# A convolutional attention layer on one core: a third score bank, the softmax total in SBUF, scores four tiles ahead

## The chip, the cores and the metric

One core of one Trainium2 chip. The metric is the device time of one execution in microseconds (us); of several runs the median is given. Shares and single instructions come from one execution that the hardware profiler took.

## The reference

For each of 8 images with 512 channels and 64 x 64 = 4096 pixels, attention over the pixels in 64 latent channels, then attention over 256 concepts, each with a residual addition:

```python
th = conv1x1(feature_map, w_theta); ph = conv1x1(feature_map, w_phi); g = conv1x1(feature_map, w_g)
lat = casual_attention(th, ph, g)                 # softmax over 4096 keys
sa_out = gamma_sa * conv1x1(lat, w_o) + feature_map
enc = conv1x1(sa_out, w_theta)
lat2 = casual_attention(enc, phi_c, phi_c)        # softmax over 256 concepts
out = gamma_moca * conv1x1(lat2, w_o) + sa_out
```

All inputs and outputs are float32.

## The kernel before

The program is written engine by engine with semaphores; each engine runs its own instructions in the order of the text. For an image b, `project` makes queries, keys and values for 8 blocks of 512 pixels, and `attend(b, j)` then runs the attention of query block j. During `attend` of image b the concept attention of image b-1 (`concept_step`) and the output of image b-2 (`output_step`) run beside it, so images 0 and 1 have less of this side work, and two tails follow the last image. The argument `side` (0, 1 or 2) says how much of it there is.

A block has 32 steps, one for each tile of 128 keys. In step t TensorE (lines 1099 to 1141) does

- one search matmul (L935) for a coming block: raw scores of which VectorE takes the row maximum (L748), in two banks `max_bank`. The maxima are needed before the block starts. The list of them is `search_plan` (L34): with `EARLY = 10` the last ten steps search already for the block after next; in the first block of an image the first 22 steps hold 32 searches, and the last two blocks have fewer or none;
- the score of tile t + 3 (`LEAD = 3`): two matmuls, high and low part (L1000, L1002), into `score_bank[t % 2]`. It waits until ACT has taken the exponential (L613) of the tile that had the bank before (L1110);
- after every eighth step (7, 15, 23, 31) the eight value products of the last eight tiles (L1125), fp32, which accumulate in `sum_bank`.

```python
pe.wait_ge(probs_ready, n + LEAD - 1)
```

ACT writes each exponential into one of `NE = 16` slots of `probs`. For the softmax's denominator every tile of `probs` is also added up: GpSimd adds the tiles with t % 4 != 3 into `pool_total` in SBUF (L496, L500), VectorE those with t % 4 == 3 into `total_bank`, a PSUM bank (L794 adds tiles 3 and 7, then L798 one tile each), two steps behind (`ADD_LAG = 2`, L877). VectorE merges both into `total` (L806) at the block's end. A slot is written again when its value product and its addition are done (L605 to L612).

```python
nc.vector.tensor_tensor(total_bank[:, :], total_bank[:, :], probs[:, t % NE, :], ALU.add)
```

The end of a block reaches into the next one: ACT copies half of the sums out of `sum_bank` (L594) ahead of the exponential of tile 2 (`LEAD - 1`, L648), VectorE adds the other half at step 3 (`DVE_FOLD`, L813), TensorE turns sums and total at step 5 (`PE_TURN`, L1013 and L1017), VectorE normalizes at step 7 (`DVE_TURN`, L820 to L826). Value products at step 7 wait for the folding, and the next block's first GpSimd addition waits for the merge.

The side work has fixed steps, in dictionaries at lines 1183 to 1193: for example `ACT_CONCEPT = {4: "lat", 11: "enc", 18: "shift", 22: "probs", 25: "sums"}`. On VectorE the residual additions of the output (L855) come at steps 27, 29, 30 and 31, and the output's matmuls (L1069, L1071) at 26, 27, 29 and 30 use two banks in turn, so the last but one and the last wait for the first and second residual addition.

PSUM has eight banks, all in use: two for scores, two for the search, one for sums, one for VectorE's total, two for the side work. In `project`, the scores' banks hold the projections and the first search of a block uses `max_bank`, `sum_bank` and `total_bank`.

SP issues all loads and stores. Among them, once the negated maxima are ready (L760, at step 22), it stores them and loads them back as the next block's shift row (L316, L319), which the first score of the next block needs at step 29 (L1108).

## Time and profile before

| what | value |
| --- | --- |
| time, median of 3 runs | 3684.81 us (3679.67 to 3689.23) |
| the profiled execution's own time | 3685.01 us |
| its span, first to last instruction | 3683.2 us |
| mean granted TensorE clock, share of full speed | 0.975 |
| PE busy | 3420.5 us, 93% |
| DVE (VectorE) busy | 2327.1 us, 63% |
| ACT (ScalarE) busy | 1778.4 us, 48% |
| POOL (GpSimd) busy | 2287.0 us, 62% |

PE is TensorE's matmul, PEld its weight load, which overlaps the matmuls. Busy time of PE is counted from modelled ends of pipelined matmuls, so neighbours overlap and a busy PE is not PE at its peak. In a group's row the mean length of one instruction stands behind the busy time, and behind the bar the engine's idle time just before these instructions with what ended it. In a timeline's row the start comes first, then the length; "x2" means two instructions of the same kind in a row, and a bracket gives idle time before it and its releaser.

### The profile page before, as it was taken

How to read it: one execution, taken by the hardware profiler on the slowest of the kernel's cores; microseconds unless marked ns; L12 is line 12 of the kernel's file. 1: busy time of each engine (PE TensorE's matmuls, PEld its weight loads, DVE VectorE, ACT ScalarE, POOL GpSimd, SP SyncE). 2: the span in 40 equal slices, each digit the busy share in tenths (PEclk: the TensorE clock that was granted, in tenths of full speed). 3: DMA queues.
4: the chain of work that ended last, by engine and by line, in shares of the span. 5: the costliest groups of instructions: out<-in, count | busy, mean ns of one | idle time of the engine just before them, and what ended most of it. 6: DMA issues, size and time to landing. Idle time of an engine off the chain costs nothing.

```text
span 3683.2 us, 57744 instructions
## 1 busy us (share of the span) xinstructions
PE 3420.5 (93%) x14568; PEld 1990.7 (54%) x14568; DVE 2327.1 (63%) x3752; ACT 1778.4 (48%) x3017; POOL 2287.0 (62%) x1732
## 2 busy tenths in 40 slices
PE   6999999998999989999899989999899999999974
PEld 5555555556555465554655556555555556555532
DVE  6766476655676466774767737666477765777543
ACT  4444454455455454454544445444454455444531
POOL 2677556673677736776467755767557775667732
PEclk9999999999999999999999999999999999999986
DMA  4000210004222242222322223222232223222278
GB/s 137 11 13 9 79 44 21 20 11 126 57 70 78 75 127 78 75 73 63 120 74 76 75 78 103 78 76 75 95 106 70 72 75 103 69 75 77 68 226 278
DMA packets 252709, 298.04 MB, mean 81 GB/s; under 512 B 116496, under 2 KB 117008, under 8 KB 252432
## 3 DMA queue, kind: packets, MB, share of 16 engines
q1 hardware_dynamic: 252432, 294.94, 26.8%
q8 instruction: 102, 1.67, 0.2%
q14 instruction: 175, 1.43, 0.1%
HBM read 185.71 MB, written 84.00 MB: 73 GB/s over the span
## 4 chain that ended last, share of the span: by engine, by line
PE 71%; DVE 12%; issue 9%; ACT 3%; POOL 2%; DMA 2%; DVEq 1%; ACTq 0%; SPq 0%; POOLq 0%
PE sum_bank L1125 21%; PE score_bank L1000 12%; PE max_bank L935 9%; PE score_bank L1002 9%; DVE tile_max L748 5%; PE score_bank L965 5%; PE side_bank L965 3%; PE side_bank L1054 3%; ACT probs L613 2%; DVE resid L855 2%; DVE total_bank L798 2%; PE side_bank L953 1%; POOL pool_total L496 1%; PE max_bank L928 1%; PE side_bank L1017 1%
## 5 line engine op out<-in xcount | busy, mean ns | idle before, releaser
L500 POOL TENSOR_TENSOR pool_total<-pool_total,probs 128x512 f32<-128x512 f32 x1408 | 1809.5, 1285 | 599.6 <-ACT probs L613 489.6
L748 DVE TENSOR_REDUCE tile_max<-max_bank 128x1 f32<-128x512 f32 (+1 forms) x1920 | 1291.7, 687 | 770.9 <-PE max_bank L935 731.3
L613 ACT ACTIVATE probs<-score_bank 128x512 f32<-128x512 f32 x2048 | 1200.0, 598 | 1028.4 <-PE score_bank L1002 960.9
L1125 PE MATMUL sum_bank<-probs,values 128*64 128x512 f32 x4096 | 935.4, 598 | 0.0
L1000 PE MATMUL score_bank<-queries,keys_high 128*128 (+1 forms) x2048 | 876.5, 428 | 44.8 <-ACT probs L613 32.3
L1002 PE MATMUL score_bank<-queries_shift,keys_low 128*128 128x512 f32 x2048 | 815.2, 398 | 0.0
L935 PE MATMUL max_bank<-keys_high,search_q 128*128 128x512 f32 x1792 | 789.8, 441 | 22.0 <-DVE tile_max L748 17.9
L1000 PEld LDWEIGHTS score_bank<-queries,keys_high 128*128 128x128 f32 x2048 | 390.1, 190 | 313.4 <-ACT probs L613 206.7
L1125 PEld LDWEIGHTS sum_bank<-probs,values 128*64 128x64 f32 x4096 | 271.4, 136 | 530.4 <-issue 491.1
L935 PEld LDWEIGHTS max_bank<-keys_high,search_q 128*128 128x128 f32 x1792 | 338.8, 189 | 300.3 <-issue 133.4
L1002 PEld LDWEIGHTS score_bank<-queries_shift,keys_low 128*128 128x128 f32 x2048 | 390.9, 191 | 69.7 <-issue 6.7
L479 POOL TENSOR_TENSOR x_low<-x_in,x_high 128x1024 fp32r<-128x1024 f32 x64 | 153.6, 2401 | 376.8 <-PE side_bank L965 368.4
L798 DVE TENSOR_TENSOR total_bank<-total_bank,probs 128x512 f32<-128x512 f32 x384 | 265.6, 692 | 92.7 <-ACT probs L613 92.6
L496 POOL TENSOR_TENSOR pool_total<-probs 128x512 f32<-128x512 f32 x64 | 81.3, 1270 | 287.9 <-DVE total L806 215.7
L594 ACT ACTIVATE sums_t<-sum_bank 64x512 f32<-64x512 f32 x64 | 38.0, 594 | 291.2 <-PE sum_bank L1125 264.9
L587 ACT ACTIVATE x_high<-x_in 128x2048 fp32r<-128x2048 f32 x62 | 118.5, 1912 | 72.9 <-DMA x_in<-in_x 72.9
L855 DVE TENSOR_TENSOR resid<-resid,side_bank 128x512 f32<-128x512 f32 x192 | 129.8, 677 | 13.8 <-PE side_bank L1071 13.8
L626 ACT ACTIVATE cqueries_shift<-side_bank 1x512 fp32r<-1x512 f32 x60 | 35.2, 587 | 211.7 <-PE side_bank L1041 211.7
L1054 PE MATMUL side_bank<-cprobs,cvalues 128*65 128x512 f32 x240 | 124.3, 602 | 1.7 <-ACT cprobs L631 1.7
L508 POOL TENSOR_TENSOR lat_split<-lat_in,lat_split 64x512 fp32r<-64x512 f32 x60 | 77.3, 1288 | 57.2 <-ACT lat_split L618 50.1
L1069 PE MATMUL side_bank<-mix_split,w_ot_high 128*128 128x512 f32 x192 | 80.3, 418 | 21.4 <-DVE resid L855 20.8
L514 POOL TENSOR_TENSOR mix_in<-mix_in 128x512 f32<-128x512 f32 x56 | 72.0, 1285 | 44.0 <-DMA mix_in<-clat_scratch 43.4
(162 smaller groups left out, 3045.4 us busy)
## 6 DMA issues: line engine op xcount, KB each, us to landing
x_in<-in_x SPq DMA_DIRECT2D x64, 1024.0 KB, 5.3
resid<-in_x SPq DMA_DIRECT2D x56, 1024.0 KB, 5.3
out<-resid SPq DMA_DIRECT2D x56, 1024.0 KB, 4.2
search_q<-queries SPq DMA_DIRECT2D x64, 256.0 KB, 4.4
lat_in<-lat_scratch SPq DMA_DIRECT2D x120, 128.0 KB, 3.0
mix_in<-lat_scratch SPq DMA_DIRECT2D x112, 128.0 KB, 3.2
mix_in<-clat_scratch SPq DMA_DIRECT2D x112, 128.0 KB, 3.2
queries_shift<-queries SPq DMA_DIRECT2D x64, 128.0 KB, 4.3
```

Of the source, the lines that this page charges most:

```text
L479: nc.gpsimd.tensor_tensor(x_low[:, 0:XPOOL, :], x_in[:, slot, 0:XPOOL, :], raw(x_high[:, slot, 0:XPOOL, :]), ALU.subtract).then_inc(x_low_ ...
L500: nc.gpsimd.tensor_tensor(pool_total[:, :], pool_total[:, :], probs[:, t % NE, :], ALU.add)\
L613: nc.scalar.activation(probs[:, t % NE, :], score_bank[t % 2][:, :], ACT.Exp).then_inc(probs_ready, 1)
L748: nc.vector.reduce_max(out, searched[:, :], AX.X).then_inc(max_taken, 1)
L798: nc.vector.tensor_tensor(total_bank[:, :], total_bank[:, :], probs[:, t % NE, :], ALU.add)\
L855: nc.vector.tensor_tensor(lane.resid[:, k, :], lane.resid[:, k, :], banks[1 - k % 2][:, :], ALU.add).then_inc(resid_added, 1)
L935: mm(max_bank[i % 2][:, :], search_q[:, parity, (i % SUBS) * PART:(i % SUBS + 1) * PART], keys_high[:, (i // SUBS) * BLOCK:(i // SUBS + 1) ...
L965: last = mm(out[:, :], weights[:, k, :], part[:, k, :], start=start and k == 0, stop=stop and k == KTILES - 1)
L1000: mm(score_bank[t % 2][:, :], keys_high[:, t * PART:(t + 1) * PART], queries_flat[:, q_cols(b, j)], start=True, stop=False)
L1002: mm(score_bank[t % 2][:, :], keys_low[:, t * PART:(t + 1) * PART], queries_shift[:, parity, :], start=False, stop=True).then_inc(scores_r ...
L1054: mm(banks[1][0:LATENT + 1, :], cvalues[:, t, :], lane.cprobs[:, t, :], start=t == 0, stop=t == CTILES - 1).then_inc(csums_ready, 1)
L1125: mm(sum_bank[half, :], values[:, u, :], probs[:, u % NE, :], start=u < 2, stop=u >= KEYTILES - 2).then_inc(probs_used, 1)
```

## The change

There are three score banks (`NS = 3`), tile t in bank t % 3; the third takes the place of `total_bank`. VectorE's total is `dve_total` in SBUF. Its additions no longer come one every four steps but at steps 7, 15, 23 and 31, those of the last eight tiles one after the other (at step 7 it is one instruction, at the others two). Scores run four tiles ahead (`LEAD = 4`), and a score waits for the exponential of the tile three before it; at the block's border, where 32 is not a multiple of 3, for the last tile that used the same bank. `EARLY` is 12. ACT's copy of the sums comes after exponential 4 instead of ahead of exponential 2; folding, turn and some side steps are moved by one or two steps.

```diff
--- before.py
+++ after.py
@@ -21,14 +21,14 @@
 POOL_TILES = [t for t in range(KEYTILES) if t % 4 != 3]
 DVE_TILES = [t for t in range(KEYTILES) if t % 4 == 3]
 DVE_SUMS = len(DVE_TILES) + 1
-ADD_LAG = 2
 XPOOL = 2
 PAIRS = BLOCKS // 2
-LEAD = 3
+LEAD = 4
+NS = 3
 
 SEARCHES = BLOCKS * SUBS
 
-EARLY = 10
+EARLY = 12
 
 
 def search_plan(first, late):
@@ -130,6 +130,7 @@
         probs = sb("probs", [PART, NE, BLOCK])
         total = sb("total", [PART, BLOCK])
         pool_total = sb("pool_total", [PART, BLOCK])
+        dve_total = sb("dve_total", [PART, BLOCK])
         g_parts = total
         sums_t = sb("sums_t", [PART, BLOCK])
         inv = sb("inv", [PART, SUBS])
@@ -158,12 +159,11 @@
         raw_ot = resid[:, 2, :]
         raw_ct = resid[:, 3, 0:CONCEPTS]
 
-        score_bank = [bank(f"score_bank{i}") for i in range(2)]
+        score_bank = [bank(f"score_bank{i}") for i in range(NS)]
         max_bank = [bank(f"max_bank{i}") for i in range(2)]
         sum_bank = bank("sum_bank")
-        total_bank = bank("total_bank")
         side_bank = [bank(f"side_bank{i}") for i in range(2)]
-        first_search_bank = max_bank + [sum_bank, total_bank]
+        first_search_bank = max_bank + [sum_bank, score_bank[2]]
 
 
         consts_in, weights_in = sem("consts_in"), sem("weights_in")
@@ -224,7 +224,7 @@
                  csums_t=x_in[0:LATENT + 1, 0, 3, :], cinv=inv, clat_out=lat_out,
                  mix_in=x_in[:, 1, 0:2, :], mix_split=x_high[:, 0, 3, :], resid=probs[:, 0:KTILES, :])]
         tail_banks = [side_bank, max_bank]
-        tail_out_banks = [score_bank, [sum_bank, total_bank]]
+        tail_out_banks = [score_bank[0:2], [sum_bank, score_bank[2]]]
 
         g_by_key = side_bank[1][:, 0:SUBS * LATENT].rearrange("p (s c) -> p s c", s=SUBS)
 
@@ -610,7 +610,7 @@
                     else:
                         act.wait_ge(pool_added, kb * len(POOL_TILES) + POOL_TILES.index(u) + 1)
                     act.wait_ge(probs_used, n - NE + 1)
-                nc.scalar.activation(probs[:, t % NE, :], score_bank[t % 2][:, :], ACT.Exp).then_inc(probs_ready, 1)
+                nc.scalar.activation(probs[:, t % NE, :], score_bank[t % NS][:, :], ACT.Exp).then_inc(probs_ready, 1)
 
             def concept_step(step, n1, had, lane=lanes[0], banks=side_bank):
                 if step == "lat":
@@ -645,9 +645,9 @@
                     copy_values(b, BLOCKS - 1)
                     copy_shift(b, 0, 0)
                 for t in range(KEYTILES):
-                    if t == LEAD - 1 and not first:
+                    exp_scores(b, j, t)
+                    if t == ACT_SUMS and not first:
                         copy_sums(b, j - 1)
-                    exp_scores(b, j, t)
                     if side >= 1 and t in ACT_CONCEPT:
                         concept_step(ACT_CONCEPT[t], n - BLOCKS, n - BLOCKS)
                     if side >= 2 and t == ACT_OUTPUT:
@@ -791,11 +791,11 @@
                 if t == DVE_TILES[1]:
                     if not (isinstance(kb, int) and kb == 0):
                         dve.wait_ge(probs_added, kb * DVE_SUMS)
-                    nc.vector.tensor_tensor(total_bank[:, :], probs[:, DVE_TILES[0] % NE, :],
+                    nc.vector.tensor_tensor(dve_total[:, :], probs[:, DVE_TILES[0] % NE, :],
                                             probs[:, DVE_TILES[1] % NE, :], ALU.add).then_inc(probs_added, 2)
                     return
                 dve.wait_ge(probs_added, kb * DVE_SUMS + DVE_TILES.index(t))
-                nc.vector.tensor_tensor(total_bank[:, :], total_bank[:, :], probs[:, t % NE, :], ALU.add)\
+                nc.vector.tensor_tensor(dve_total[:, :], dve_total[:, :], probs[:, t % NE, :], ALU.add)\
                     .then_inc(probs_added, 1)
 
             def merge_sums(b, j):
@@ -803,7 +803,7 @@
                 dve.wait_ge(probs_added, (kb + 1) * DVE_SUMS - 1)
                 dve.wait_ge(pool_added, (kb + 1) * len(POOL_TILES))
                 dve.wait_ge(sums_turned, kb + FIRST)
-                nc.vector.tensor_tensor(total[:, :], total_bank[:, :], pool_total[:, :], ALU.add)\
+                nc.vector.tensor_tensor(total[:, :], dve_total[:, :], pool_total[:, :], ALU.add)\
                     .then_inc(probs_added, 1)
 
             def fold_sums(b, j):
@@ -874,15 +874,16 @@
                         negate_max(b, j + 1)
                     if t == DVE_FOLD and not first:
                         fold_sums(b, j - 1)
-                    add_share(b, j, t - ADD_LAG)
+                    if t % AV == AV - 1:
+
+                        for u in range(t - AV + 1, t + 1):
+                            add_share(b, j, u)
                     if t == DVE_TURN and not first:
                         normalize(b, j - 1)
                     if side >= 1 and t in DVE_CONCEPT:
                         concept_step(DVE_CONCEPT[t], n - BLOCKS, n - BLOCKS)
                     if side >= 2 and t in DVE_OUTPUT:
                         output_step(DVE_OUTPUT[t], n - 2 * BLOCKS, n - 2 * BLOCKS)
-                for t in range(KEYTILES - ADD_LAG, KEYTILES):
-                    add_share(b, j, t)
                 merge_sums(b, j)
 
             def tail(pair, concept):
@@ -997,9 +998,9 @@
 
             def score(b, j, t, parity):
 
-                mm(score_bank[t % 2][:, :], keys_high[:, t * PART:(t + 1) * PART], queries_flat[:, q_cols(b, j)],
+                mm(score_bank[t % NS][:, :], keys_high[:, t * PART:(t + 1) * PART], queries_flat[:, q_cols(b, j)],
                    start=True, stop=False)
-                mm(score_bank[t % 2][:, :], keys_low[:, t * PART:(t + 1) * PART], queries_shift[:, parity, :],
+                mm(score_bank[t % NS][:, :], keys_low[:, t * PART:(t + 1) * PART], queries_shift[:, parity, :],
                    start=False, stop=True).then_inc(scores_ready, 1)
 
             def turn(b, j):
@@ -1085,8 +1086,8 @@
                     pe.wait_ge(shift_taken, b + 1)
                     pe.wait_ge(values_ready, (b + 1) * BLOCKS + FIRST)
                     for t in range(LEAD):
-                        if t >= 2:
-                            pe.wait_ge(probs_ready, kb * KEYTILES + t - 1)
+                        if t >= NS:
+                            pe.wait_ge(probs_ready, kb * KEYTILES + t - NS + 1)
                         score(b, 0, t, 0)
                 plan = search_plan(first, late)
 
@@ -1107,7 +1108,10 @@
                             pe.wait_ge(shift_loaded[1 - parity], 16 * (b * (BLOCKS // 2) + (j + 1) // 2 + 1))
                             pe.wait_ge(row_loaded[1 - parity],
                                        16 * (b * (BLOCKS // 2 - parity) + (j + 2 - parity) // 2))
-                        pe.wait_ge(probs_ready, n + LEAD - 1)
+
+                        held = ahead - NS if not KEYTILES <= ahead < KEYTILES + NS else max(
+                            u for u in range(KEYTILES) if u % NS == (ahead - KEYTILES) % NS)
+                        pe.wait_ge(probs_ready, kb * KEYTILES + held + 1)
                         if ahead < KEYTILES:
                             score(b, j, ahead, parity)
                         else:
@@ -1180,13 +1184,14 @@
 
 
 
-DVE_FOLD, DVE_TURN = 3, 7
-PE_TURN = {5: 0}
+ACT_SUMS = LEAD
+DVE_FOLD, DVE_TURN = 4, 7
+PE_TURN = {6: 0}
 PE_CONCEPT = {8: "enc", 12: "max", 15: "shift", 18: "scores 0", 19: "scores 1", 21: "sums 0", 22: "sums 1",
               25: "turn"}
-ACT_CONCEPT = {4: "lat", 11: "enc", 18: "shift", 22: "probs", 25: "sums"}
+ACT_CONCEPT = {2: "lat", 11: "enc", 18: "shift", 22: "probs", 25: "sums"}
 DVE_CONCEPT = {10: "enc", 13: "max", 25: "normalize"}
-POOL_CONCEPT = 5
+POOL_CONCEPT = 4
 PE_OUTPUT = {26: 0, 27: 1, 29: 2, 30: 3}
 POOL_OUTPUT = {"mix": 12, "low": 18}
 ACT_OUTPUT = 16
```

## Rows read from the trace of the kernel before

**Rows 1.** The page: busy us, share of the span, instructions.

```profile
PE 3420.5 (93%) x14568; PEld 1990.7 (54%) x14568; DVE 2327.1 (63%) x3752; ACT 1778.4 (48%) x3017; POOL 2287.0 (62%) x1732
```

**Rows 2.** The page, costliest groups: busy us, mean ns | idle before.

```profile
L1000 PE MATMUL score_bank<-queries,keys_high 128*128 (+1 forms) x2048 | 876.5, 428 | 44.8 <-ACT probs L613 32.3
L1002 PE MATMUL score_bank<-queries_shift,keys_low 128*128 128x512 f32 x2048 | 815.2, 398 | 0.0
L935 PE MATMUL max_bank<-keys_high,search_q 128*128 128x512 f32 x1792 | 789.8, 441 | 22.0 <-DVE tile_max L748 17.9
L1000 PEld LDWEIGHTS score_bank<-queries,keys_high 128*128 128x128 f32 x2048 | 390.1, 190 | 313.4 <-ACT probs L613 206.7
...
L798 DVE TENSOR_TENSOR total_bank<-total_bank,probs 128x512 f32<-128x512 f32 x384 | 265.6, 692 | 92.7 <-ACT probs L613 92.6
```

**Rows 3.** Timeline, PE, steps 0 to 4 of one block: start us, us.

```profile
2000.66 0.50 PE L935 MATMUL max_bank<-keys_high,search_q 128*128 128x512 f32 x1
...
2001.46 0.40 PE L935 MATMUL max_bank<-keys_high,search_q 128*128 128x512 f32 x1
2002.07 0.50 PE L1000 MATMUL score_bank<-queries,keys_high 128*128 x1 [0.21 <-ACT probs L613]
2002.40 0.40 PE L1002 MATMUL score_bank<-queries_shift,keys_low 128*128 128x512 f32 x1
2002.64 0.40 PE L935 MATMUL max_bank<-keys_high,search_q 128*128 128x512 f32 x1
...
2003.33 0.40 PE L935 MATMUL max_bank<-keys_high,search_q 128*128 128x512 f32 x1
2003.64 0.50 PE L1000 MATMUL score_bank<-queries,keys_high 128*128 x1
```

**Rows 4.** Timeline, ACT, the same stretch.

```profile
2000.80 0.59 ACT L594 ACTIVATE sums_t<-sum_bank 64x512 f32<-64x512 f32 x1 [4.79 <-PE sum_bank L1125]
2001.42 1.09 ACT L613 ACTIVATE probs<-score_bank 128x512 f32<-128x512 f32 x2
2002.99 0.60 ACT L613 ACTIVATE probs<-score_bank 128x512 f32<-128x512 f32 x1 [0.48 <-PE score_bank L1002]
```

**Rows 5.** Timeline, PE, the same block: turn and value products.

```profile
2005.91 0.41 PE L1013 MATMUL side_bank<-ident,sums_t 65*128 65x65 f32 x4
...
2006.52 0.48 PE L935 MATMUL max_bank<-keys_high,search_q 128*128 128x512 f32 x1
...
2008.07 3.65 PE L1125 MATMUL sum_bank<-probs,values 128*64 128x512 f32 x16
2011.66 0.50 PE L935 MATMUL max_bank<-keys_high,search_q 128*128 128x512 f32 x1
...
2019.41 3.65 PE L1125 MATMUL sum_bank<-probs,values 128*64 128x512 f32 x16
...
2031.93 3.65 PE L1125 MATMUL sum_bank<-probs,values 128*64 128x512 f32 x16
...
2042.94 0.50 PE L1069 MATMUL side_bank<-mix_split,w_ot_high 128*128 128x512 f32 x1 [0.58 <-DVE resid L855]
...
2044.29 3.65 PE L1125 MATMUL sum_bank<-probs,values 128*64 128x512 f32 x16
...
2055.29 3.65 PE L1125 MATMUL sum_bank<-probs,values 128*64 128x512 f32 x16
```

**Rows 6.** Line L794 on VectorE: duration ns, min/median/max.

```profile
L794 DVE TENSOR_TENSOR total_bank<-probs x64: 687/690/1780, 104.6 to 3481.0; 128x512 f32<-128x512 f32 x64
```

**Rows 7.** Timeline, POOL and DVE, one addition of L794.

```profile
1700.43 5.67 POOL L500 TENSOR_TENSOR pool_total<-pool_total,probs 128x512 f32<-128x512 f32 x4 [0.22 <-ACT probs L613]
...
1700.52 1.74 DVE L794 TENSOR_TENSOR total_bank<-probs 128x512 f32<-128x512 f32 x1
```

**Rows 8.** Timeline, POOL, four additions.

```profile
2008.06 5.34 POOL L500 TENSOR_TENSOR pool_total<-pool_total,probs 128x512 f32<-128x512 f32 x4 [0.22 <-POOL lat_split L508]
```

**Rows 9.** Timeline, DVE, the window after step 15.

```profile
2023.71 1.39 DVE L748 TENSOR_REDUCE tile_max<-max_bank 128x1 f32<-128x512 f32 x2 [2.54 <-PE max_bank L935]
```

## The prediction

> **What bounds the kernel now.** The page's engine line comes first: TensorE is busy 93% of the span, GpSimd 62%, VectorE 63% [rows 1]. TensorE is thus the bound, but its idle time understates what it loses. The score's first matmul (L1000) shows 32.3 us of waiting for ACT's exponentials, while the weight load ahead of it shows 206.7 us of the same wait, and the matmul takes 428 ns on average against 398 for its twin L1002, which never waits [rows 2]: a matmul that comes late is drawn out, and that counts as busy.
>
> The timeline shows how a late score costs. In a step that nothing holds, search, score high and score low take 0.69 us, 0.23 each (2002.64 to 2003.33) [rows 3]. The score that was held started 0.61 after its search (2001.46 to 2002.07) where 0.23 is usual, and its second half came 0.33 later, not 0.23: a wait of 0.38 and 0.10 for the restart [rows 3]. What held it was ACT: the copy of the sums (L594) stands ahead of tile 2's exponential and itself waits for the last value product [rows 4]. Without such an event the two banks hold: the score at 2002.07 gets its exponential at 2002.99, 0.60 long, and the next score in that bank starts at 2003.64 [rows 3, 4]. A bank's round is so 1.57 us, or 0.785 per tile with two banks, against a step of 0.69. With three it is 0.52.
>
> A block (512 queries, 32 steps) runs from one group of eight value products to the fifth: 2008.07, 2019.41, 2031.93, 2044.29, 2055.29, that is 11.34, 12.52, 12.36 and 11.00 us [rows 5].
>
> **The change, part by part.** I set each quarter of that block against what its matmuls need. Common to all: 3.59 for the products (2008.07 to 2011.66) [rows 5], 0.80 for the first step after them (2000.66 to 2001.46) [rows 3], five steps of 0.69, and 1.55 for the last two up to the products (2006.52 to 2008.07) [rows 5]: 9.39.
>
> Steps 0 to 7: with the turn (0.61, 2005.91 to 2006.52) [rows 5] 10.00, against 11.00. The copy of the sums moves behind exponential 4, and scores 0 to 3 are exponentiated while the products run, so neither the copy nor the two-bank round holds a score: gain 1.0. The folding moves from step 3 to 4 and the turn from 5 to 6, so both still have two or three steps; the latent copy moves on ACT from step 4 to 2 and on GpSimd from 5 to 4, into the products' time.
>
> Steps 8 to 15: concept encoding and maxima are five more matmuls' worth (1.15): 10.54 against 11.34. Here ACT waits for the encoding and copies it twice ahead of exponential 12, and step 11's score needs exponential 12 with either kernel (tile 14 with two banks, 15 with three). So I give back half: gain 0.4, bounds 0 and 0.8.
>
> Steps 16 to 23: shift, two concept scores (five matmuls, 1.15) and two fp32 sums, each as long as two value products (4 x 0.45): 12.34 against 12.52: gain 0.2, bounds 0 and 0.2.
>
> Steps 24 to 31: eight output matmuls (1.84) and a small turn (0.1): 11.33 against 12.36, gain 1.0. Of that 0.58 and a restart is the last output, which waits for VectorE's residual addition [rows 5]; VectorE runs its softmax addition ahead of that one at step 29 and now runs it at 31, after it.
>
> Together 2.6 us of 47.2.
>
> VectorE's seven additions a block cost the same where nothing interferes: six had one operand in PSUM, 692 ns [rows 2]; the first has both in SBUF, median 690 [rows 6]. But the first also shows 1780 at most [rows 6]. One such started 0.09 after a run of four GpSimd additions and took 1.74 [rows 7]; that run took 5.67, where another of four took 5.34 [rows 8]. So an addition that meets GpSimd costs VectorE up to 1.05 and GpSimd 0.33, and all seven can now meet it. GpSimd has room (62%, at most 2.3 more in 47). VectorE's room is the time of the products: after step 15 it stood idle 2.54 until the next search came [rows 9]. Two additions that both meet GpSimd take 3.48, 0.94 too long; but two additions have also left the steps ahead of the window, which opens it by up to 1.38. So between 0 and 0.94 a block; I take 0.3, nearer to 0, since 2.54 + 1.38 exceeds 3.48. After step 7 the normalization stands behind the one addition there, and TensorE's encoding at step 8 waits for it; 1.74 at most leaves half of the 3.59. At step 31 GpSimd is done with its tiles, and two additions more than the merge fit ahead of step 0.
>
> The Trainium skill, "SBUF — State Buffer", section "Who interferes with whom", speaks against the change: a VectorE instruction with two SBUF inputs and a GpSimd one that reads SBUF exclude each other for a whole instruction, the later one waiting out the earlier. By that rule a meeting would cost 1.34 - 0.09 + 0.69 = 1.94, not the 1.74 measured, a pair 0.40 more, and the sum below would be some 16 us higher if every pair paid it.
>
> Waits and queues: no DMA is added. Searches of the block after next begin two steps sooner (step 20), so the negated maxima, and behind them the shift row's store and load on SP, come two steps sooner and are needed one step sooner (28). The score at step 28 now waits for exponential 30, two steps behind its score instead of three: with the outputs between, 2 x 0.69 + 0.92 = 2.3 covers the round of 1.57; in the first image, without outputs, 0.2 a block may show.
>
> The sum: 40 inner blocks (blocks 1 to 5 of eight images) at 2.6 - 0.3 give 92. The last two blocks of each image have fewer searches or none, so a step shrinks towards 0.46 and the two-bank round binds harder: 0.785 against 0.52 gains 0.26 a tile, some 2 us over the tiles that the products don't cover, beside the sums' copy: I take 2.8 for each of 16, 45 in all, bounds 1 and 4.5. The first blocks get 44 searches for 42 and hang on VectorE's maxima, two of which take 1.39 [rows 9], so a search costs as much as a step: they lose 1.4 to the searches, win at the additions and later steps: 1 for each of 8, 8 in all, bounds -1 and 2. Gain 145 of the profiled execution's 3685.0 us, which equals the median of the runs (3684.8): **3540**.
>
> **Rivals.** (1) The maxima take over. Two need 1.39 [rows 9], a pair of steps 1.38: VectorE has no slack within a stretch, and TensorE's 17.9 us of waiting for it [rows 2] may be small only because scores held the searches back. Against it, the folding, concept and residual work falls where TensorE has side matmuls too. If half the gain turns into waits at L935: 3612. (2) Meetings cost their upper bound in each of the two windows with a pair and in the first: 2.0 a block more than assumed for nothing, 40 x 0.6 + 53 = 77: 3608. (3) The third bank doesn't do what it is for: the waits come from ACT's own extra copies, so only the sums' copy and the residual addition pay, 1.2 x 40 + 16: 3620. (4) Slower: a VectorE addition waits out not one GpSimd addition but the whole run, as each next one is already queued. The run at 2008.06 ends at 2013.40 [rows 8], and the next search starts at 2011.66 [rows 5]; 0.49 more and VectorE is 2.2 late, in three windows 6.6 a block, less 2.6: 4 x 56 blocks, 3909. It decides from 0.87 a window. Against it stands that the addition in [rows 7] got through after one GpSimd addition, not after four.
>
> **How the numbers follow.** Forecast 0.66, (1) 0.12, (2) 0.10, (3) 0.05, (4) 0.04, no change 0.03. Everything at its good end gives 3685 - (3.0 x 40 + 72 + 16) = 3477, everything at its bad end 3685 - (1.06 x 40 + 16 - 8) = 3635; neither comes all at once, so 3490 to 3625, which takes in (1) to (3). 0.3% is 11 us, about what a measurement of this kernel can tell from no change; beyond it faster has the forecast and (1) to (3), 0.93, slower 0.04.
>
> **What would show it.** Right: L1000's mean near 398, the weight load's wait for ACT below 70 us, L594's wait no longer ahead of a late score, the value products of an inner block 10.0, 10.9, 12.3 and 11.4 apart, VectorE's additions with a mean between 0.9 and 1.4 us. L935's waits for the maxima would grow with (1), the additions' mean would pass 1.7 with (2), L1000 would stay above 415 with (3). The forecast is wrong if blocks stay above 46 us.

## The result and the profile after

The changed kernel takes 3543.82 us (median of 4 runs, 3538.12 to 3545.61) against 3684.93 of the kernel before in the same comparison: a ratio of 0.9615, 95% interval 0.9598 to 0.9632. The profiled execution takes 3543.5 us, its span 3541.7. The forecast was 3540. The mean granted clock is 0.972 against 0.975 before. Within every image, from the first value products to the last, it is 1.00 in both kernels, and lower only between the images, so the gain is not the clock's. Lines have moved: the score is now L1001 and L1003, the search L936, the value products L1129.

The page of the kernel after, busy time and costliest groups, as [rows 1, 2]:

```profile
PE 3324.4 (94%) x14568; PEld 2023.3 (57%) x14568; DVE 2548.4 (72%) x3752; ACT 1746.9 (49%) x3017; POOL 2387.2 (67%) x1732
...
L500 POOL TENSOR_TENSOR pool_total<-pool_total,probs 128x512 f32<-128x512 f32 x1408 | 1907.4, 1355 | 351.4 <-ACT probs L613 231.4
L1001 PE MATMUL score_bank<-queries,keys_high 128*128 (+1 forms) x2048 | 844.3, 412 | 21.7 <-ACT probs L613 12.0
...
L936 PE MATMUL max_bank<-keys_high,search_q 128*128 128x512 f32 x1792 | 779.4, 435 | 20.2 <-DVE tile_max L748 15.0
...
L798 DVE TENSOR_TENSOR dve_total<-dve_total,probs 128x512 f32<-128x512 f32 x384 | 430.4, 1121 | 61.4 <-ACT probs L613 52.9
```

The groups of weight loads, with all their releasers:

```profile
L1001 PEld LDWEIGHTS score_bank<-queries,keys_high 128*128 128x128 f32 x2048 | 391.1, 191 | 182.1 <-issue 67.9 <-ACT probs L613 61.6
```

The weight load's wait for ACT fell from 206.7 us to 61.6, the score's first matmul from 428 ns to 412, and TensorE's busy time, which held part of the waiting, by 96 us. VectorE's additions went from 692 ns to 1121, yet waiting for the maxima fell from 17.9 to 15.0.

PE's timeline, value products of one inner block and, between them, the first steps after the block's start; then ACT's timeline of these steps, as [rows 3 to 5]:

```profile
1896.99 3.65 PE L1129 MATMUL sum_bank<-probs,values 128*64 128x512 f32 x16
...
1909.15 3.65 PE L1129 MATMUL sum_bank<-probs,values 128*64 128x512 f32 x16
...
1920.69 3.65 PE L1129 MATMUL sum_bank<-probs,values 128*64 128x512 f32 x16
1924.27 0.50 PE L936 MATMUL max_bank<-keys_high,search_q 128*128 128x512 f32 x1
1924.61 0.39 PE L1001 MATMUL score_bank<-queries,keys_high 128*128 x1
...
1925.30 0.39 PE L1001 MATMUL score_bank<-queries,keys_high 128*128 x1
...
1930.73 3.65 PE L1129 MATMUL sum_bank<-probs,values 128*64 128x512 f32 x16
...
1941.53 3.65 PE L1129 MATMUL sum_bank<-probs,values 128*64 128x512 f32 x16
```

```profile
1925.42 0.60 ACT L613 ACTIVATE probs<-score_bank 128x512 f32<-128x512 f32 x1 [3.87 <-PE score_bank L1003]
1926.04 0.59 ACT L594 ACTIVATE sums_t<-sum_bank 64x512 f32<-64x512 f32 x1
1926.66 2.84 ACT L613 ACTIVATE probs<-score_bank 128x512 f32<-128x512 f32 x5
```

Scores follow each other 0.69 us apart from the first step on. ACT had nothing left when exponential 4 came, copied the sums behind it, and then ran five exponentials in a row without making a score wait. The quarters here are 12.16, 11.54, 10.04 and 10.80 us.

The table has these quarters for all kernels, as means over 25 inner blocks (blocks 1 to 5 of images 2 to 6), worked out from the starts of the value products; a quarter is named by the steps in it. "First block" is the time from the first block's products at step 7 to those of the next block, as a mean over images 2 to 6. The ratio, with its 95% interval, is to the kernel before in the same comparison.

| kernel | us | ratio, interval | steps 0-7 | 8-15 | 16-23 | 24-31 | first block |
| --- | --- | --- | --- | --- | --- | --- | --- |
| before | 3684.9 | 1 | 11.00 | 11.34 | 12.49 | 12.36 | 51.5 |
| after | 3543.8 | 0.9615 (0.9598-0.9632) | 10.07 | 10.80 | 12.16 | 11.55 | 49.9 |
| e1_two_banks | 3628.0 | 0.9844 (0.9827-0.986) | 10.97 | 10.97 | 12.49 | 11.55 | 50.8 |
| e2_pairs_psum | 3610.3 | 0.9798 (0.9782-0.9815) | 11.04 | 10.97 | 12.49 | 11.55 | 49.4 |
| e3_sums_later | 3682.3 | 0.9995 (0.9986-1.0005) | 10.97 | 11.35 | 12.50 | 12.36 | 51.5 |
| e4_spread_sbuf | 3666.8 | 0.9951 (0.9935-0.9968) | 10.08 | 11.18 | 12.60 | 12.57 | 56.0 |
| e5_lead3 | 3562.8 | 0.9661 (0.9644-0.9677) | 10.07 | 10.68 | 12.32 | 11.55 | 49.9 |
| e6_early10 | 3525.4 | 0.9563 (0.9547-0.9579) | 10.07 | 10.80 | 12.15 | 11.55 | 48.4 |
| e7_enc12 | 3550.2 | 0.9624 (0.9608-0.964) | 10.08 | 11.12 | 12.24 | 11.55 | 49.9 |
| e8_small_adds | 3529.1 | 0.9571 (0.9555-0.9587) | 10.07 | 10.81 | 12.14 | 11.53 | 49.9 |
| e9_moves_undone | 3567.8 | 0.9673 (0.9654-0.9693) | 10.51 | 10.79 | 12.16 | 11.55 | 50.3 |
| e10_early10_max13 | 3507.9 | 0.9517 (0.9497-0.9537) | 10.07 | 10.67 | 12.16 | 11.55 | 47.4 |

### The profile page after: what moved, and what is told of

Its sections match the earlier page's. It is cut to its first block, busy times and chain, and to the rows that moved or that the text cites. A ratio compares the mean times of both kernels' runs of the same rounds, so it can differ in the third digit from the quotient of the medians.

```text
span 3541.7 us, 57777 instructions
## 1 busy us (share of the span) xinstructions
PE 3324.4 (94%) x14568; PEld 2023.3 (57%) x14568; DVE 2548.4 (72%) x3752; ACT 1746.9 (49%) x3017; POOL 2387.2 (67%) x1732
## 4 chain that ended last, share of the span: by engine, by line
PE 85%; DVE 5%; issue 5%; DMA 2%; POOL 2%; ACT 1%; DVEq 0%; SPq 0%; ACTq 0%; POOLq 0%
PE sum_bank L1129 25%; PE score_bank L1001 13%; PE score_bank L1003 13%; PE max_bank L936 12%; PE score_bank L966 4%; PE side_bank L966 3%; PE side_bank L1055 3%; DVE tile_max L748 2%; PE side_bank L954 1%; PE side_bank L1070 1%; PE side_bank L1072 1%; POOL pool_total L500 1%; PE max_bank L929 1%; PE side_bank L1018 1%; PE side_bank L1050 1%
## 5 line engine op out<-in xcount | busy, mean ns | idle before, releaser
L500 POOL TENSOR_TENSOR pool_total<-pool_total,probs 128x512 f32<-128x512 f32 x1408 | 1907.4, 1355 | 351.4 <-ACT probs L613 231.4
L613 ACT ACTIVATE probs<-score_bank 128x512 f32<-128x512 f32 x2048 | 1155.0, 598 | 766.8 <-PE score_bank L1003 710.8
L1129 PE MATMUL sum_bank<-probs,values 128*64 128x512 f32 x4096 | 935.4, 598 | 0.0
L1001 PE MATMUL score_bank<-queries,keys_high 128*128 (+1 forms) x2048 | 844.3, 412 | 21.7 <-ACT probs L613 12.0
L1003 PE MATMUL score_bank<-queries_shift,keys_low 128*128 128x512 f32 x2048 | 816.0, 398 | 0.0
L936 PE MATMUL max_bank<-keys_high,search_q 128*128 128x512 f32 x1792 | 779.4, 435 | 20.2 <-DVE tile_max L748 15.0
L1129 PEld LDWEIGHTS sum_bank<-probs,values 128*64 128x64 f32 x4096 | 271.4, 136 | 531.6 <-issue 468.7
L936 PEld LDWEIGHTS max_bank<-keys_high,search_q 128*128 128x128 f32 x1792 | 338.8, 189 | 282.7 <-issue 139.4
L1001 PEld LDWEIGHTS score_bank<-queries,keys_high 128*128 128x128 f32 x2048 | 391.1, 191 | 182.1 <-issue 67.9
L798 DVE TENSOR_TENSOR dve_total<-dve_total,probs 128x512 f32<-128x512 f32 x384 | 430.4, 1121 | 61.4 <-ACT probs L613 52.9
L1003 PEld LDWEIGHTS score_bank<-queries_shift,keys_low 128*128 128x128 f32 x2048 | 390.9, 191 | 85.4 <-issue 6.7
L621 ACT ACTIVATE cqueries<-side_bank 64x512 fp32r<-64x512 f32 x60 | 35.6, 593 | 254.3 <-PE side_bank L1028 254.3
L514 POOL TENSOR_TENSOR mix_in<-mix_in 128x512 f32<-128x512 f32 x56 | 72.1, 1287 | 50.3 <-DMA mix_in<-clat_scratch 49.6
L794 DVE TENSOR_TENSOR dve_total<-probs 128x512 f32<-128x512 f32 x64 | 83.7, 1308 | 8.3 <-ACT probs L613 8.3
```

Source lines behind the costliest of these rows:

```text
L500: nc.gpsimd.tensor_tensor(pool_total[:, :], pool_total[:, :], probs[:, t % NE, :], ALU.add)\
L613: nc.scalar.activation(probs[:, t % NE, :], score_bank[t % NS][:, :], ACT.Exp).then_inc(probs_ready, 1)
L798: nc.vector.tensor_tensor(dve_total[:, :], dve_total[:, :], probs[:, t % NE, :], ALU.add)\
L936: mm(max_bank[i % 2][:, :], search_q[:, parity, (i % SUBS) * PART:(i % SUBS + 1) * PART], keys_high[:, (i // SUBS) * BLOCK:(i // SUBS + 1) ...
L1001: mm(score_bank[t % NS][:, :], keys_high[:, t * PART:(t + 1) * PART], queries_flat[:, q_cols(b, j)], start=True, stop=False)
L1003: mm(score_bank[t % NS][:, :], keys_low[:, t * PART:(t + 1) * PART], queries_shift[:, parity, :], start=False, stop=True).then_inc(scores_ ...
```

## The experiments

**The third bank taken away again** (e1_two_banks, from the kernel after; within the blocks the freed bank lies idle).

```diff
-LEAD = 4
-NS = 3
+LEAD = 3
+NS = 2
...
```

> The changed kernel with two score banks and scores three tiles ahead again; the order of the sums' copy, the small moved steps and VectorE's paired additions in SBUF stay. Theory A (three parts of like size: the sums' and latent copies no longer ahead of an exponential, the residual addition no longer behind a softmax addition, the third bank): an inner block loses 0.7 to 1.0 us of its 2.6, the last two blocks of an image 2 to 3 us each, so 3600 to 3635 us. Theory B (the third bank brings nearly all): the two-bank round of 1.57 us binds every tile again, 3655 us or more. Theory C (the bank does nothing, the moved steps do all): within 15 us of 3544.

84 us of the 141 are gone. That is inside theory A's range, but an inner block loses 1.40 us, not 0.7 to 1.0: the blocks lose 103 us in all, and the start and the ends of the images, where the kernel after is slower, give 17 back. Steps 0 to 7 are back at 10.97, although the sums' copy is still behind the exponentials; 16 to 23 are back too, and 8 to 15 lose 0.17. Steps 24 to 31 keep their whole gain, so the bank has no part in it. Three tiles ahead with the third bank kept leave the blocks as they are (e5_lead3 below), so the loss is the bank's and not the lead's.

**Only the pairs, in PSUM** (e2_pairs_psum, from the kernel before).

```diff
-                    add_share(b, j, t - ADD_LAG)
+                    if t % AV == AV - 1:
+                        for u in range(t - AV + 1, t + 1):
+                            add_share(b, j, u)
...
-                for t in range(KEYTILES - ADD_LAG, KEYTILES):
-                    add_share(b, j, t)
```

> The kernel before with one thing changed: VectorE's additions, still in PSUM, come in pairs at steps 7, 15, 23 and 31. Theory A: the last output matmul no longer waits for the residual addition (0.65 us a block where there is output, 46 blocks) and step 13 loses its wait for the maxima (0.1 to 0.2): 25 to 40 us faster than before, 3645 to 3660. Theory B (scores bind all the time): within 12 us of 3685, since the scores' waits take the place of what is freed.

The pairs alone bring 74 us, about twice what theory A said: a miss. Inner blocks give 40 us, first blocks 16, the last two of the images 5, the start and the ends of the images 14. In steps, that is 0.37 us a block in steps 8 to 15, 0.81 in 24 to 31 (there the kernel after has no more), 2.1 in a first block. VectorE's timeline of it, around the output's residual additions:

```profile
1904.85 0.68 DVE L855 TENSOR_TENSOR resid<-resid,side_bank 128x512 f32<-128x512 f32 x1
1906.69 0.68 DVE L855 TENSOR_TENSOR resid<-resid,side_bank 128x512 f32<-128x512 f32 x1
1907.88 0.68 DVE L855 TENSOR_TENSOR resid<-resid,side_bank 128x512 f32<-128x512 f32 x1
1909.08 1.42 DVE L798 TENSOR_TENSOR total_bank<-total_bank,probs 128x512 f32<-128x512 f32 x2
```

No softmax addition stands among the residual additions any more, and the last output no longer waits as in [rows 5]; both additions run after 1908.79, when the value products have begun. In PSUM they take 695 ns on average.

**Only the moves of the sums' steps** (e3_sums_later, from the kernel before; folding, turn and latent copy as in the change).

```diff
-                    if t == LEAD - 1 and not first:
-                        copy_sums(b, j - 1)
                     exp_scores(b, j, t)
+                    if t == ACT_SUMS and not first:
+                        copy_sums(b, j - 1)
...
```

> The kernel before with the sums' copy moved behind exponential 3, the folding, the turn and the latent copy moved as in the change; two banks, three tiles ahead, additions in PSUM as before. Theory A: steps 1, 3 and 4 of an inner block lose 0.9 us of waits, but with two banks some of it comes back as the round of 1.57 us: 0.4 to 0.9 a block over 56 blocks, 3635 to 3662. Theory B: within 15 us of 3685.

Theory B: nothing that can be measured. PE's and ACT's timelines of it show why:

```profile
1950.83 0.60 ACT L613 ACTIVATE probs<-score_bank 128x512 f32<-128x512 f32 x1 [3.37 <-PE score_bank L1002]
1951.45 0.59 ACT L594 ACTIVATE sums_t<-sum_bank 64x512 f32<-64x512 f32 x1
1952.07 1.09 ACT L613 ACTIVATE probs<-score_bank 128x512 f32<-128x512 f32 x2
```

```profile
1952.72 0.50 PE L1000 MATMUL score_bank<-queries,keys_high 128*128 x1 [0.28 <-ACT probs L613]
```

The copy has only gone from in front of one exponential to in front of another; with two banks a score waits for that one too, two steps later.

**The moves undone, three banks kept** (e9_moves_undone, from the kernel after: ACT's copy ahead of exponential 2, folding at 3, turn at 5, latent copy at 4 and 5).

```diff
-                    exp_scores(b, j, t)
                     if t == ACT_SUMS and not first:
                         copy_sums(b, j - 1)
+                    exp_scores(b, j, t)
...
-ACT_SUMS = LEAD
-DVE_FOLD, DVE_TURN = 4, 7
-PE_TURN = {6: 0}
+ACT_SUMS = 2
+DVE_FOLD, DVE_TURN = 3, 7
+PE_TURN = {5: 0}
...
```

> The changed kernel (three banks, four ahead, pairs, EARLY = 12) with every move of the sums' steps undone: ScalarE's copy of the sums ahead of exponential 2 again, folding at step 3, turn at 5, latent copy at 4 on ScalarE and 5 on GpSimd. Theory A (the third bank alone brought the first quarter's gain; with three banks a late exponential 2 no longer holds a score): 3540 to 3552 us, first quarter 10.05 to 10.25 us. Theory B (the move was worth nothing with two banks but is needed for three, because the copy waits for the last product and exponentials 2 to 4 stand behind it): first quarter 10.5 to 10.9, 3565 to 3585 us, a wait at steps 1 to 4.

Theory B: 24 us slower than the kernel after, and inside the blocks only in steps 0 to 7 (10.51). PE's and ACT's timelines of it:

```profile
1892.84 0.50 PE L1001 MATMUL score_bank<-queries,keys_high 128*128 x1 [0.21 <-ACT probs L613]
```

```profile
1891.57 0.59 ACT L594 ACTIVATE sums_t<-sum_bank 64x512 f32<-64x512 f32 x1 [5.23 <-PE sum_bank L1129]
1892.19 1.09 ACT L613 ACTIVATE probs<-score_bank 128x512 f32<-128x512 f32 x2
```

This is the wait of [rows 3, 4] again, at the second step. So the 0.93 us of this quarter are 0.49 for the bank and 0.44 for the moves, and the moves pay only with the bank: without it 0.03.

**The additions spread out again, in SBUF** (e4_spread_sbuf, from the kernel after).

```diff
-                    if t % AV == AV - 1:
-                        for u in range(t - AV + 1, t + 1):
-                            add_share(b, j, u)
+                    add_share(b, j, t - 2)
...
+                for t in range(KEYTILES - 2, KEYTILES):
+                    add_share(b, j, t)
```

> The changed kernel with VectorE's additions one every four steps as before (two steps behind), still in SBUF. Theory A (the meetings with GpSimd are real, up to 1.05 us each, but hidden under the value products): additions now stand between the maxima, each meeting delays the next maximum, and the residual addition stands behind one again: 1 to 2.5 us a block, 3600 to 3690 us. Rival D (the meetings cost nothing anywhere): only the residual addition's wait returns, 3565 to 3585.

Only 18 us are left of the 141, inside theory A's range. The additions are as long as in the kernel after (mean 1112 ns), but stand between maxima, and in PE's groups the search waits for them:

```profile
L935 PE MATMUL max_bank<-keys_high,search_q 128*128 128x512 f32 x1792 | 794.9, 444 | 59.5 <-DVE tile_max L748 52.6
```

A first block, which has 44 searches, takes 6 us more. Part of this is the place alone: in PSUM, spreading the additions costs an inner block 1.15 us (the kernel before against only the pairs), here it costs 1.85; a first block 2.1 and 6.1. Meeting GpSimd thus seems to have a price of its own, which the value products hide once the additions lie under them. How much of the difference is the meetings' is not shown, since the two comparisons also differ in the number of banks.

**VectorE's additions without their length** (e8_small_adds, from the kernel after; 4 of 512 columns, into a scratch tile, VectorE's total held at 1.0, so its share of the denominator is left out).

```diff
...
-                nc.vector.tensor_tensor(dve_total[:, :], dve_total[:, :], probs[:, t % NE, :], ALU.add)\
+                nc.vector.tensor_tensor(dve_small[:, :], dve_small[:, :], probs[:, t % NE, 0:4], ALU.add)\
```

> The changed kernel with VectorE's seven additions a block cut to 4 of 512 columns, into a scratch tile, its total held at 1.0: VectorE's share of the softmax's denominator is left out. What remains is the order of everything else. Theory A (the meetings of VectorE's additions with GpSimd's cost nothing in inner blocks, since the products cover them, and about 1 us in each first block, where maxima bind): 3525 to 3540 us; inner blocks gain at most 0.1 us, GpSimd's additions return from 1355 to some 1285 ns. Theory B (meetings still cost the 0.3 us a block that the prediction took): 3515 to 3530 us, inner blocks 44.6 to 44.3, waits at the search after each group of products gone. Theory C (nothing anywhere): 3541 to 3546 us.

The time is inside theory A's range, but not for its reason. Inner blocks gain 0.03, and the first blocks, where I expected 1 us, nothing. The short additions are still held at times (149 to 1279 ns, mean 468), so the run takes away most of their length, not every meeting. Of the 15 us, 11 are gained after the last value products of the images (the sum over the eight borders of the time from there to the next image's first at step 7, or to the end). 4.6 of these stand behind image 0 and are read below. 5.2 stand behind the last image, and are not shown to be the additions': five kernels with SBUF additions of full length (e1, e4, e6, e7 and e10) take 172 to 173 us there, the kernel after 176 and this one 171.

**Three tiles ahead with three banks** (e5_lead3, from the kernel after).

```diff
-LEAD = 4
+LEAD = 3
```

> The changed kernel with scores three tiles ahead instead of four; all else, the third bank too, stays. Theory A (the banks alone set the round: tile t needs the exponential three tiles before it with either lead, so the fourth tile ahead brings nothing to the steps; at step 11 the score then needs exponential 11, which stands ahead of the encoding's copies on ScalarE, instead of 12, so the 0.3 us held there goes too): 3530 to 3548 us, value products of an inner block 10.1, 10.5 to 10.8, 12.2 and 11.6 apart. Theory B (the fourth tile ahead is half of what the bank brought, because ScalarE needs the lead over its own copies): 3565 to 3590 us, with waits for exponentials back at steps 0 to 4 and 15 to 19.

The steps do what theory A says, the total misses both ranges by an end that neither theory had: inner blocks take 44.62 us (after: 44.58), first blocks the same, and 16 of the 19 us are lost between images. The timelines of VectorE and PE at the end of image 3, of the kernel after and then of this one:

```profile
1669.80 0.68 DVE L813 TENSOR_TENSOR sums_t<-sum_bank,sums_t 64x512 f32<-64x512 f32 x1 [2.31 <-issue]
1670.54 0.47 PE L1014 MATMUL side_bank<-ident,sums_t 65*128 65x65 f32 x4 [1.25 <-DVE sums_t L813]
```

```profile
1681.32 0.68 DVE L813 TENSOR_TENSOR sums_t<-sum_bank,sums_t 64x512 f32<-64x512 f32 x1 [5.86 <-issue]
1682.06 0.69 PE L1014 MATMUL side_bank<-ident,sums_t 65*128 65x65 f32 x4 [4.67 <-DVE sums_t L813]
```

The folding waits for nothing that the profile shows. Counted from the last copy, merge or product that it follows, it starts late by 1.8 to 2.0 us at the ends of images 2 to 5 in the kernel after, 4.8 to 5.5 here and up to 1.7 in the kernel before, and at no other image's end in any of the three. Counted from VectorE's own last instruction, as in the brackets, it comes after 2.1 to 2.3 us in the kernel after, 5.4 to 5.9 here, and 4.8 to 6.0 in the kernel before, where the wait for the copy of the sums covers most of it. Images 2 to 6 are the turns of a loop in the program, so these four ends are where it jumps back. TensorE waits for the folding, 1.25 us in the kernel after and 4.67 here; over the stretch from the last products to the first search of the projection the granted clock is 1.00 there and 0.79 here (the windows view: 1663.3 to 1681.8 and 1671.1 to 1695.7 us). What VectorE's wait is, and why this lead lengthens it, stays open.

**The old reach of the searches** (e6_early10, from the kernel after).

```diff
-EARLY = 12
+EARLY = 10
```

> The changed kernel with EARLY = 10 as before, so that the first block of an image has 42 searches again instead of 44. Theory A (as the prediction took it: two more searches cost each first block 1.4 us, which the end of the image gives back only in part): 3530 to 3538 us, the quarter of steps 8 to 15 of first blocks 14.3 instead of 15.05. Theory B (the first blocks' quarter got longer because two additions of VectorE stand ahead of maxima there, and searches only moved between blocks): 3541 to 3548 us and 15.0.

18 us faster, more than theory A gave. The quarter of steps 8 to 15 of a first block is 13.50 instead of 15.05: it holds 12 searches instead of 13, and this one costs the 1.5 us. The eight first blocks give 11 us, image 0's end 4, the other borders and the start the rest. Nothing needs the earlier searches: the inner blocks take the same time, and block 6, which has searches left, 0.5 more on average.

**The encoding one step later** (e7_enc12, from the kernel after).

```diff
-ACT_CONCEPT = {2: "lat", 11: "enc", 18: "shift", 22: "probs", 25: "sums"}
-DVE_CONCEPT = {10: "enc", 13: "max", 25: "normalize"}
+ACT_CONCEPT = {2: "lat", 12: "enc", 18: "shift", 22: "probs", 25: "sums"}
+DVE_CONCEPT = {11: "enc", 13: "max", 25: "normalize"}
```

> The changed kernel with ScalarE's part of the concept encoding one step later (11 to 12) and VectorE's too (10 to 11). The stall that stayed is that of the score at step 11, 0.30 us a block, which needs exponential 12, queued behind ScalarE's two copies. Theory A (it goes, since exponential 12 now stands ahead of the copies, and the score of step 12 finds them done): 0.2 to 0.3 us in each of some 48 blocks, 3528 to 3536 us, second quarter 10.5 to 10.6. Theory B (the copies hold the next score instead): 3541 to 3547 us, the wait standing at step 12 or 13.

A miss: the 0.30 us that the score at step 11 still waits in the kernel after are gone, but the concept maxima's matmuls now wait for VectorE, and an inner block takes 0.41 more. The total can't be told from that of the kernel after, since the intervals overlap. PE's groups of it (0.0 us in the kernel after):

```profile
L1035 PE MATMUL side_bank<-ckeys_high,cqueries 128*128 128x256 f32 x240 | 44.0, 306 | 19.0 <-DVE cqueries L833 19.0
```

**The whole concept chain one step later, and EARLY = 10** (e10_early10_max13, from the kernel after).

```diff
-EARLY = 12
+EARLY = 10
...
-PE_CONCEPT = {8: "enc", 12: "max", 15: "shift", 18: "scores 0", 19: "scores 1", 21: "sums 0", 22: "sums 1",
+PE_CONCEPT = {8: "enc", 13: "max", 15: "shift", 18: "scores 0", 19: "scores 1", 21: "sums 0", 22: "sums 1",
...
-ACT_CONCEPT = {2: "lat", 11: "enc", 18: "shift", 22: "probs", 25: "sums"}
-DVE_CONCEPT = {10: "enc", 13: "max", 25: "normalize"}
+ACT_CONCEPT = {2: "lat", 12: "enc", 18: "shift", 22: "probs", 25: "sums"}
+DVE_CONCEPT = {11: "enc", 14: "max", 25: "normalize"}
```

> The changed kernel with EARLY = 10 and the whole concept chain one step later: ScalarE's encoding copies after exponential 12, VectorE's encoding at step 11, the maxima's matmuls at 13 and their reductions at 14. In the run that moved only the encoding, the maxima's matmuls waited 0.61 us for it at step 12 (the row of step 13). Theory A (with the maxima moved too, neither step 11 nor the maxima wait): second quarter of inner blocks 10.5 to 10.6 instead of 10.80, 3508 to 3516 us. Theory B (the encoding's chain through ScalarE and VectorE is as late as before wherever it stands, and the shift at step 15 or the maxima wait now): 10.8 to 11.1, 3525 to 3540 us.

3507.9 us, 1.0% below the kernel after and 4.8% below the one before: the fastest here. PE's groups of it:

```profile
L936 PE MATMUL max_bank<-keys_high,search_q 128*128 128x512 f32 x1792 | 779.7, 435 | 6.6 <-DVE tile_max L748 2.7
...
L1035 PE MATMUL side_bank<-ckeys_high,cqueries 128*128 128x256 f32 x240 | 39.3, 286 | 1.2 <-DVE cqueries L833 1.1
```

The concept maxima wait no longer, and the searches wait 2.7 us in all instead of 15.0 (5.9 with EARLY = 10 alone). Inner blocks give 0.13, less than the 0.2 to 0.3 expected: the 0.30 of step 11 are gained, but steps 12 to 14 take 0.17 more together. A first block gives 1.0 beside what EARLY = 10 gives, and the ends of the images most of the rest.

## Why the prediction was right, and where it was not

The total was right to 4 us, in part by luck: 40 inner blocks gave 98.6 us (predicted 92), the last two blocks of the images 41.4 (45), the first blocks 12.1 (8), and against these stand 10.5 us lost at the start and at the images' ends, of which the prediction said nothing. The terms inside a block, too, hold less well than their sum.

- **Steps 0 to 7, gain 1.0:** measured 0.93, by the two causes named. The copy and the two-bank round each hold a score, and the runs show that removing one alone is worth 0.03 (the moves) or 0.49 (the bank). Rival (3) priced "only the sums' copy and residual addition pay" as if the copy could pay alone; that price was wrong.
- **Steps 8 to 15, gain 0.4 for the bank:** measured 0.54, of which 0.37 is the pairs' and only 0.17 the bank's. The step that failed is the silence about VectorE's own addition at step 9. VectorE's timeline before, and PE's search of step 13 in the block of [rows 5]:

```profile
2014.18 0.69 DVE L794 TENSOR_TENSOR total_bank<-probs 128x512 f32<-128x512 f32 x1
2014.78 0.68 DVE L748 TENSOR_REDUCE tile_max<-max_bank 128x1 f32<-128x512 f32 x1
2015.50 0.68 DVE L833 TENSOR_TENSOR cqueries<-side_bank,cqueries 64x512 fp32r<-64x512 f32 x1
2016.21 1.98 DVE L748 TENSOR_REDUCE tile_max<-max_bank 128x1 f32<-128x512 f32 x3
```

```profile
2016.96 0.50 PE L935 MATMUL max_bank<-keys_high,search_q 128*128 128x512 f32 x1
```

  The addition stands ahead of the maximum of step 10, the encoding and the maximum of step 11, and the search of step 13 comes when that last one is taken. With only the pairs moved, step 12 takes 1.17 us from search to search instead of 1.44, and step 13 0.70 instead of 0.80, which is the 0.37. Step 15 falls from 4.78 to 4.61 only with the third bank. The step-11 wait for exponential 12 stayed as I said, 0.30 before and after.
- **Steps 16 to 23, gain 0.2:** measured 0.33. With two banks it is 0, so it is the bank's, as taken.
- **Steps 24 to 31, gain 1.0:** measured 0.81, all of it from the softmax addition that no longer precedes a residual addition. The wait for the residual addition at the output's second bank is 1.0 us in all now. The mechanism was right, the term too large by 0.2: I had set the quarter against a sum of bare distances (11.33) that the kernel after doesn't reach.
- **0.3 us for the meetings with GpSimd:** not paid. VectorE's timeline after shows the pair and the next maximum:

```profile
1909.40 2.89 DVE L798 TENSOR_TENSOR dve_total<-dve_total,probs 128x512 f32<-128x512 f32 x2
1913.28 1.40 DVE L748 TENSOR_REDUCE tile_max<-max_bank 128x1 f32<-128x512 f32 x2 [0.99 <-PE max_bank L936]
...
1920.99 1.41 DVE L798 TENSOR_TENSOR dve_total<-dve_total,probs 128x512 f32<-128x512 f32 x2
```

  A pair that meets GpSimd takes 2.89 us, and VectorE still stands idle for 0.99 before the next search; at step 31 GpSimd is done and the pair takes 1.41. So it is in every block: in the 25 inner blocks of the table VectorE is idle for at least 0.68 us ahead of the first maximum behind each group of products, and that maximum starts as soon after the products as in the kernel before (0.65 us at step 15, 0.47 at the others). With additions of 4 columns the inner block gains only 0.03. I had priced two blocked additions in a row at 3.48. The Trainium skill's rule ("SBUF — State Buffer", section "Who interferes with whom"), by which the later instruction waits out the earlier, fits the longest addition, 1.80 us, which is 1.1 above the shortest, less than one GpSimd addition of 1.28. The 16 us that it would have added to the sum aren't there, because the window covers the pair.
- **The first blocks** lose 1.5 us to the two extra searches, as worked out (1.4), and win 3.1 elsewhere. The prediction took this loss as part of the change; the run with EARLY = 10 shows that it wasn't needed.
- **Between the images** I predicted no change. 6 us are lost at the end of image 0, where there is no side work and steps are short. GpSimd's timeline there, before and after:

```profile
399.57 8.39 POOL L500 TENSOR_TENSOR pool_total<-pool_total,probs 128x512 f32<-128x512 f32 x6 [0.61 <-ACT probs L613]
```

```profile
376.51 24.33 POOL L500 TENSOR_TENSOR pool_total<-pool_total,probs 128x512 f32<-128x512 f32 x16 [0.44 <-POOL pool_total L500]
```

  Before, GpSimd caught up and waited for exponentials. After, it runs sixteen additions without waiting for one, 1.52 us apart where 1.40 was usual before, and the merge ends 9.3 us after the last value products began instead of 3.3. With TensorE faster and GpSimd's additions longer, GpSimd has become what bounds this block. With VectorE's additions cut to 4 columns GpSimd's are 1281 ns again and the merge ends at 6.1, so about half of the delay comes without longer additions. The other changes, 2.6 us lost at the start, 3.9 behind image 6 and 3.8 behind the last against 5.8 gained behind images 1 to 5, are not explained. Where more is lost the granted clock is lower (behind image 0 0.94 before and 0.90 after, behind image 6 0.98 and 0.94); which of the two follows from the other is not shown.

Of the rivals, none came: the maxima's wait did not grow (1), the additions' mean stayed at 1.12 us (2), the bank was worth 84 us (3), and no addition of VectorE lasted longer than 1.80 us, so none waited out a run of GpSimd's (4). The signs named came out nearly all: weight-load wait 61.6 (below 70), quarters 10.07, 10.80, 12.16 and 11.55 (10.0, 10.9, 12.3 and 11.4), additions 1.12 us (0.9 to 1.4). L1001's mean is 412 ns where I named 398, but in the inner blocks it is 398 (415 before), with a late score mainly at step 11, by 0.30 us a block. The rest is in the first blocks (431) and in the last two of an image (440), for which I had named no sign.

## What to carry to other kernels

When two things hold the same instruction, undoing one can show nothing: the copy's move alone measured no change and was worth 24 us beside the third bank. An operation that gets slower but moves under work that VectorE doesn't share can be free, and a short one that stands ahead of something urgent is not: seven additions a block cost 74 us by their place, and at most 15 by being 60% longer, next to none of it in inner blocks. After a change that speeds up the common block, read the uncommon ones too: here the first block, the shortest block and the borders of the images held most of another 36 us.

## What the runs showed that was not expected

- VectorE's addition with both operands in SBUF is held by GpSimd for at most 1.1 us: the durations of L798 go from 677 to 1795 ns, and those of 4 columns from 149 to 1279. The hold adds to the instruction whatever its length, and GpSimd's own additions (1285 ns before) grow to 1355 only beside VectorE's long ones (1281 beside the short). In the run with the pairs in PSUM, where one operand of L798 is in PSUM and both of L794's are in SBUF, only L794 is held:

```profile
L798 DVE TENSOR_TENSOR total_bank<-total_bank,probs x384: 681/699/700, 108.2 to 3436.4; 128x512 f32<-128x512 f32 x192
```

```profile
L794 DVE TENSOR_TENSOR total_bank<-probs x64: 690/1508/1765, 96.4 to 3404.0; 128x512 f32<-128x512 f32 x64
```

- VectorE stands idle up to 6 us at the loop's turn with no visible cause, and the size of it differs between kernels that differ in one constant. In the run with three tiles ahead the folding came late by 12.7 us more in all at these four places, and the borders there took 20 us more; only the quarters of the blocks showed that the steps were as good.
